# Attention and covariance gate on eight cores: where the staging of transposed pairs and the small loads stand

### Which function is being tuned?

```python
def _L0_conv_ref(x, gamma):              # p: channels x pixels, q its transpose
    s = jnp.einsum('bcn,bnd->bcd', p, q)
    m = jax.nn.softmax(s, axis=-1)
    n = jnp.einsum('bnc,bcd->bnd', q, m)
    ...
    out = gamma * n_new + xp
def _L1_conv_ref(x, w1, b1, w2, b2):     # CROP = 48, ITER_N = 5, M = 48 * 48
    x_sub = x[:, oh:oh + ch, ow:ow + cw, :]
    xs = x_sub.reshape(b, c, M)
    ...
    cov = jnp.einsum('bcm,mn,bdn->bcd', xs, I_hat, xs)
    ... # Newton-Schulz square root y of cov / trace(cov), times sqrt(trace(cov))
    y = jnp.mean(y, axis=-1).reshape(b, 1, 1, c)
    y = jax.nn.relu(_conv2d_same(y, w1, b1))
    y = jax.nn.sigmoid(_conv2d_same(y, w2, b2))
    return y * x
x = x + _L0_conv_ref(_gn(x), L0_conv_gamma)      # _gn: group norm, 32 groups
x = x + _L1_conv_ref(_gn(x), L1_conv_w1, L1_conv_b1, L1_conv_w2, L1_conv_b2)
```

### What was edited?

All 40 pairs outside the crop are staged for DMA transposes; the transposes of the first four by PE go. Their staging stands in the stages "rank" and "max". The E step of "sw" goes, and four E steps stand between crop units, after units 3, 5, 8 and 10, in place of three behind the last. The eight S steps of "cov" and "casm" and the two of "crop" become eight in "covs", ahead of the waits for the covariance; two S steps move from "w2" into "last", with two more. The loads of the two biases stand behind the weights' loads, and gamma's behind all of x. Three more groups have their column sums on DVE, and the fold of these sums stands after the last group.

```diff
-DVE_SUMS = tuple(range(1, 25, 2))
+DVE_SUMS = tuple(range(1, 30, 2))
-FOLD_AFTER = 28
+FOLD_AFTER = GROUPS - 1
-CHAIN = [("asm", "RRRRRR", GRAM_BANKS), ("rank", "RRTT", MAX_BANKS), ("max", "TT", MAX_BANKS), ("sw", "E", TP_BANKS),
-         ("crop", "SSEEE", CROP_BANKS), ("cov", "SSSSEE", TP_BANKS), ("casm", "SSSSEE", COV_BANKS), ("norm", "SS", ROOT_BANKS)]
+CHAIN = [("asm", "RRRRRR", GRAM_BANKS), ("rank", "RRSS", MAX_BANKS), ("max", "SS", MAX_BANKS),
+         ("crop3", "E", CROP_BANKS), ("crop5", "E", CROP_BANKS), ("crop8", "E", CROP_BANKS), ("crop10", "E", CROP_BANKS), ("covs", "S" * 8, ()),
+         ("cov", "E", TP_BANKS), ("casm", "EEE", COV_BANKS), ("norm", "SS", ROOT_BANKS)]
-CHAIN += [("w1", "SSEE", ROOT_BANKS), ("w2", "SSEE", ROOT_BANKS), ("gate", "EE", ROOT_BANKS), ("last", "EE", ROOT_BANKS)]
+CHAIN += [("w1", "SSEE", ROOT_BANKS), ("w2", "EE", ROOT_BANKS), ("gate", "EE", ROOT_BANKS), ("last", "EESSSS", ROOT_BANKS)]
...
-                if i == 7:
-                    sp.dma_start(b1c[:, :], ...
-                    sp.dma_start(b2c[:, :], ...
-                    sp.dma_start(gam[:, :], ...
+            sp.dma_start(gam[:, :], gamma.rearrange("(a n) -> a n", a=1).broadcast_to([P, 1])).then_inc(gamma_in, 16)
             for gr in KEPT:
...
             sp.dma_start(w2c, tap2).then_inc(weights_in, 16)
+            sp.dma_start(b1c[:, :], ...
+            sp.dma_start(b2c[:, :], ...
+            for s in range(len(OTHER_PAIRS) // 2):
+                t0 = 2 * OTHER_PAIRS[2 * s]
                 sp.wait_ge(sl_done, 2 * s + 2)
                 sp.dma_start_transpose(...).then_inc(turned[s % STAGES], 16)
...
             def s_step(n, i):                      # ACT
-                if i // 2 >= STAGES:
+                if i // 2 < STAGES:
+                    act.wait_ge(turned_kept, 16 * KEEP)
+                else:
                     act.wait_ge(turned[(i // 2) % STAGES], 16 * (i // 2 // STAGES))
                 copy(staged(i)[:, :, 0:C], xs[:, t0:t0 + 2, :]).then_inc(sh_done, 1)
...
+            fill("covs")                           # ACT
             act.wait_ge(e["cov"], 1)
...
+            fill("covs")                           # DVE
             pieces("cov", ("c0e", "c1e", "cu0", "cu1"))
...
             pe.wait_ge(e["wsp"], 1)
-            fill("sw")
+            pe.wait_ge(turned_kept, 16 * KEEP)
             pe.wait_ge(e["Q"], 1)
...
             for i in range(1, len(CROPMM)):
                 crop_product(i)
-            fill("crop")
+                fill_after_unit(i)                 # PE and ACT: fill(f"crop{i}") where it is a stage
...
+                is_turned(EARLY_PAIRS[i])          # PE: waits for this pair's DMA transpose, if it has one
                 product(step_banks[BANK_OF[n]], EARLY_PAIRS[i], wsp).then_inc(early_ps, 1)
```

More of the change, by code:

```diff
@@ L45 @@
 CROP_PAIRS = [c * (CT // 2) + i for c in CROP_CHUNKS for i in range(CT // 2)]
-T_PAIRS, STAGED_PAIRS = OTHER_PAIRS[:4], OTHER_PAIRS[4:]
 STAGES = 4
-DVE_SUMS = tuple(range(1, 25, 2))
+DVE_SUMS = tuple(range(1, 30, 2))
 PE_SUMS = tuple(g for g in range(GROUPS) if g not in DVE_SUMS)
-FOLD_AFTER = 28
+FOLD_AFTER = GROUPS - 1
 QUADRANT = 32
@@ L68 @@
 ROOT_BANKS = TP_BANKS + ("ROW", "MAT")
-CHAIN = [("asm", "RRRRRR", GRAM_BANKS), ("rank", "RRTT", MAX_BANKS), ("max", "TT", MAX_BANKS), ("sw", "E", TP_BANKS),
-         ("crop", "SSEEE", CROP_BANKS), ("cov", "SSSSEE", TP_BANKS), ("casm", "SSSSEE", COV_BANKS), ("norm", "SS", ROOT_BANKS)]
+CHAIN = [("asm", "RRRRRR", GRAM_BANKS), ("rank", "RRSS", MAX_BANKS), ("max", "SS", MAX_BANKS),
+         ("crop3", "E", CROP_BANKS), ("crop5", "E", CROP_BANKS), ("crop8", "E", CROP_BANKS), ("crop10", "E", CROP_BANKS), ("covs", "S" * 8, ()),
+         ("cov", "E", TP_BANKS), ("casm", "EEE", COV_BANKS), ("norm", "SS", ROOT_BANKS)]
 CHAIN += [(f"n{i}", "SSE", ROOT_BANKS) for i in range(6)] + [(f"v{i}", "SSE", ROOT_BANKS) for i in range(4)]
-CHAIN += [("w1", "SSEE", ROOT_BANKS), ("w2", "SSEE", ROOT_BANKS), ("gate", "EE", ROOT_BANKS), ("last", "EE", ROOT_BANKS)]
+CHAIN += [("w1", "SSEE", ROOT_BANKS), ("w2", "EE", ROOT_BANKS), ("gate", "EE", ROOT_BANKS), ("last", "EESSSS", ROOT_BANKS)]
 def steps_of(chain):
-    n, plan, kinds = 0, {}, {"R": 0, "T": 0, "E": 0, "S": 0}
+    n, plan, kinds = 0, {}, {"R": 0, "E": 0, "S": 0}
     for stage, kinds_here, _ in chain:
@@ L82, in steps_of @@
             n, kinds[kind] = n + 1, kinds[kind] + 1
-    assert [kinds[k] for k in "RTS"] == [len(RING_PAIRS), len(T_PAIRS), len(STAGED_PAIRS)], kinds
+    assert [kinds[k] for k in "RS"] == [len(RING_PAIRS), len(OTHER_PAIRS)], kinds
     return plan, kinds["E"]
@@ L108 @@
 BANK_OF, BANK_BEFORE = banks_of(CHAIN)
-LAST_R, LAST_T = (max(i for stage in ("asm", "rank", "max") for _, k, i in STEPS[stage] if k == kind) for kind in "RT")
-EARLY_PAIRS = (T_PAIRS + CROP_PAIRS)[:EARLY]
-LATE_PAIRS = (T_PAIRS + CROP_PAIRS)[EARLY:] + STAGED_PAIRS
+IN_ORDER = OTHER_PAIRS[:4] + CROP_PAIRS + OTHER_PAIRS[4:]
+EARLY_PAIRS, LATE_PAIRS = IN_ORDER[:EARLY], IN_ORDER[EARLY:]
 WARM_UP = 24
@@ L218, in build @@
         x_in = [sem(f"x_in{i}") for i in range(len(LOADS))]
-        weights_in, small_in = sem("weights_in"), sem("small_in")
+        weights_in, small_in, gamma_in = sem("weights_in"), sem("small_in"), sem("gamma_in")
         pool_const, dve_const = sem("pool_const"), sem("dve_const")
@@ L222, in build @@
         accd_done = sem("accd_done")
-        t_done, hT_done, lT_done = sem("t_done"), sem("hT_done"), sem("lT_done")
         r_done, r_copied = sem("r_done"), sem("r_copied")
@@ L258, in both_rows @@
             return row[:, :].rearrange("p (a c) -> p a c", a=1).broadcast_to([P, 2, C])
-        def split_x(q):
-            both = xs[:, 2 * q:2 * q + 2, :].bitcast(f16)
-            return both[:, :, 0:C], both[:, :, C:2 * C]
         def ns_bank(i, product, m, columns):
@@ L309, in _ @@
             sp.dma_start(w2c, tap2).then_inc(weights_in, 16)
-            for s in range(len(STAGED_PAIRS) // 2):
-                t0 = 2 * STAGED_PAIRS[2 * s]
+            sp.dma_start(b1c[:, :], b1.rearrange("(k p) -> p k", p=P),
+                         allow_slow_non_contiguous=True).then_inc(small_in, 16)
+            sp.dma_start(b2c[:, :], b2.rearrange("(k p) -> p k", p=P),
+                         allow_slow_non_contiguous=True).then_inc(small_in, 16)
+            for s in range(len(OTHER_PAIRS) // 2):
+                t0 = 2 * OTHER_PAIRS[2 * s]
                 sp.wait_ge(sl_done, 2 * s + 2)
@@ L371, in _ @@
             copy = lambda o, i: nc.scalar.activation(o, i, ACT.Copy)
[L373 to L376, removed]
             def e_step(n, i):
@@ L389, in s_step, with fill_after_unit @@
             def s_step(n, i):
-                t0 = 2 * STAGED_PAIRS[i]
-                if i // 2 >= STAGES:
+                t0 = 2 * OTHER_PAIRS[i]
+                if i // 2 < STAGES:
+                    act.wait_ge(turned_kept, 16 * KEEP)
+                else:
                     act.wait_ge(turned[(i // 2) % STAGES], 16 * (i // 2 // STAGES))
                 copy(staged(i)[:, :, 0:C], xs[:, t0:t0 + 2, :]).then_inc(sh_done, 1)
-            fill = filling(R=r_step, T=t_step, E=e_step, S=s_step)
+            fill = filling(R=r_step, E=e_step, S=s_step)
+            def fill_after_unit(i):
+                if f"crop{i}" in STEPS:
+                    fill(f"crop{i}")
             for gr in range(GROUPS):
@@ L488, in link @@
                 dve.wait_ge(link_sem, links[0])
[L490 to L493, removed]
             def s_step(n, i):
-                t0 = 2 * STAGED_PAIRS[i]
+                t0 = 2 * OTHER_PAIRS[i]
                 dve.wait_ge(sh_done, i + 1)
                 tt(staged(i)[:, :, C:2 * C], xs[:, t0:t0 + 2, :], staged(i)[:, :, 0:C], ALU.subtract).then_inc(sl_done, 1)
-            fill = filling(T=t_step, S=s_step)
+            fill = filling(S=s_step)
             def column(dst, per_group):
@@ L615, in _ @@
             link(v.reciprocal(rden[:, :], den[:, :]))
-            dve.wait_ge(small_in, 3 * 16)
+            dve.wait_ge(gamma_in, 16)
             link(stt(out=acol[:, :], in0=rden[:, :], scalar=gam[:, 0:1], in1=r0col[:, :], op0=ALU.mult, op1=ALU.mult))
@@ L746, in _ @@
             dve.wait_ge(e["h1ps"], 1)
+            dve.wait_ge(small_in, 2 * 16)
             link(tt(hid[:, 0, :], COL[:, C_H:C_H + KB], b1c[:, :], ALU.add))
@@ L771, in _ @@
             tt(wf[:, :, 1, :], V[:, :, :], wf[:, :, 0, :], ALU.subtract).then_inc(e["q"], 1)
+            fill("last")
             dve.wait_ge(e["beta"], 1)
@@ L798, in free_bank, with is_turned @@
                     _, kind, i = ALL_STEPS[before]
[L799 to L808, removed]
+                    pe.wait_ge(dict(R=r_copied, E=early_done)[kind], i + 1)
+            def is_turned(q):
+                if q in OTHER_PAIRS:
+                    s = OTHER_PAIRS.index(q) // 2
+                    pe.wait_ge(turned[s % STAGES], 16 * (s // STAGES + 1))
             def r_step(n, i):
```

(20 more changed lines are left out.)

### What does the profiler show before the change?

The page is one execution under the profiler, slowest core; times in us unless marked ns, Lnnn a source line. Parts: engine busy times, 40 slices in busy tenths (PEclk is TensorE's granted clock), DMA queues, the critical chain, the costliest instruction groups (busy, mean ns, idle before and its releaser), DMA issues.

```text
span 225.1 us, 3692 instructions; the slowest of 8 cores (220.5 to 225.1 us)
## 1 busy us (share of the span) xinstructions
PE 201.1 (89%) x1468; PEld 141.9 (63%) x1468; DVE 166.3 (74%) x299; ACT 102.4 (45%) x153; POOL 41.4 (18%) x48
## 2 busy tenths in 40 slices
PE   2778969999999869987999199999999999999991
PEld 2334423444445757523759078899998888888881
DVE  4579959999922988798917956666667999995451
ACT  4345536756702594699909457778652000000000
POOL 2000000000000101100000101000007999996000
PEclk9999996999999999999999769999999999999999
DMA  7999599999999940000040699999996999999995
GB/s 175 272 314 333 209 316 325 346 330 298 208 206 191 188 120 3 0 1 0 3 93 0 125 180 210 208 204 154 225 166 124 371 337 343 336 347 340 352 361 205
DMA packets 62817, 47.95 MB, mean 213 GB/s; under 512 B 55632, under 2 KB 56144, under 8 KB 61136
## 3 DMA queue, kind: packets, MB, share of 16 engines
q1 hardware_dynamic: 60928, 40.90, 72.9%
q10 hardware_dynamic: 1872, 6.82, 8.7%
HBM read 17.30 MB, written 16.78 MB: 151 GB/s over the span
## 4 chain that ended last, share of the span: by engine, by line
PE 51%; DVE 8%; ACT 5%; issue 1%; DVEq 0%
PE TP L824 15%; PE G L824 8%; PE ROW L824 6%; PE X L824 4%; PE G L841 4%; PE MAT L824 4%; ACT parts L371 2%; DVE kept L498 2%; PE COL L849 2%; PE X L841 2%; ACT kept L429 2%; PE G L957 2%; PE G L958 1%; DVE parts L660 1%; PE ROW L855 1%; DVE kept L658 1%
## 5 line engine op out<-in xcount | busy, mean ns | idle before, releaser
L895 PE MATMUL G<-parts 128*128 128x512 f16 x96 | 37.7, 393 | 1.5 <-DVE parts L550 1.5
L371 ACT ACTIVATE parts<-xs 128x1024 f16<-128x1024 f32 x24 | 24.5, 1052 | 22.4 <-DMA xs<-in_x 19.8
L550 DVE TENSOR_TENSOR parts<-xs,parts 128x1024 f16<-128x1024 f32 x24 | 28.4, 1219 | 7.8 <-ACT parts L371 7.8
L896 PE MATMUL G<-parts 128*128 128x384 f16 x96 | 32.1, 335 | 0.0
L371 ACT ACTIVATE kept<-xs 128x512 f16<-128x512 f32 (+1 forms) x44 | 28.4, 701 | 7.2 <-DMA xs<-kept 3.6
L498 DVE TENSOR_TENSOR kept<-xs,kept 128x512 f16<-128x512 f32 x36 | 23.0, 687 | 4.4 <-ACT kept L371 3.8
L365 POOL TENSOR_TENSOR xs<-xs,kept 128x512 f32<-128x512 f32 x14 | 17.8, 1271 | 29.6 <-ACT xs L371 29.6
L824 PE MATMUL TP<-wsp,xs 128*128 128x256 f16 x180 | 21.8, 272 | 0.0
L895 PEld LDWEIGHTS G<-parts 128*128 128x128 f16 x96 | 9.6, 100 | 15.6 <-issue 4.6
L824 PEld LDWEIGHTS TP<-wsp,xs 128*128 128x128 f16 x180 | 17.6, 99 | 2.6
L824 PE MATMUL G<-wf,xs 128*128 128x256 f16 x156 | 18.2, 273 | 0.0
(11 more groups left out here) (241 smaller groups left out, 342.3 us busy)
## 6 DMA issues: line engine op xcount, KB each, us to landing
xs<-in_x SPq DMA_DIRECT2D x13, 1024.0 KB, 22.6
out<-xs SPq DMA_DIRECT2D x18, 512.0 KB, 7.8
out<-xs ACTq DMA_DIRECT2D x13, 512.0 KB, 8.5
xs<-in_x SPq DMA_DIRECT2D x6, 512.0 KB, 8.7
kept<-in_L_conv_w SPq DMA_DIRECT2D x2, 256.0 KB, 3.6
out<-xs SPq DMA_DIRECT2D x2, 256.0 KB, 3.4
xs<-kept SPq DMA_TRANSPOSE x26, 5.1
b1c<-in_L_conv_b SPq DMA_DIRECT2D x1, 1.0 KB, 20.3
```

What stands on the lines that cost most here:

```text
L371: copy = lambda o, i: nc.scalar.activation(o, i, ACT.Copy)
L550: tt(half_of(gr)[:, :, C:2 * C], x_g, half_of(gr)[:, :, 0:C], ALU.subtract).then_inc(l_done, 1)
L895: mm(G0[:, :], h[:, 0:P], h, **io)
L896: last = mm(G1[:, 0:3 * P], h[:, P:C], h[:, P:2 * C], **io)
```

### How long did it take before?

| what | before |
|---|---|
| time, median of 3 runs | 227.4 us (226.94 to 227.93) |
| time of the profiled execution | 227.06 us |
| span of its slowest core (core 3) | 225.1 us |
| PE busy | 201.1 us (89%) |
| DVE busy | 166.3 us (74%) |
| ACT busy | 102.4 us (45%) |
| ACT copy of a product, `xs<-TP`, mean of 21 | 680 ns |
| DVE column sum of a group, `accd<-accd,xs`, mean of 12 | 1217 ns |

### What was predicted before the run?

Bound by Gram products fed by loads until about 70 us, then chains across PE, ACT and DVE, with PE and DMA both full from 126 us; terms sum to -9.3, so 218.3 us, range 214.5 to 222.5.

### Did it help?

The kernel now needs 1.9% more time.

The change made the kernel slower: 232.17 us (median of four runs, 230.43 to 248.34) against 227.67 us (226.94 to 228.03); ratio 1.0191, 95% interval 1.0135 to 1.0246. The run of 248.34 us, in which two cores ran at a mean granted clock of 0.856, is left out of the ratio; the other three took 230.43 to 233.26 us. The profiled execution is the longest of these three, 233.26 us, with a span of 231.3 us on core 6; the other cores took 223.9 to 228.9 us.

The account below looks back on a forecast made before the run.

Parts of the forecast that it names:

- The late pairs cost PE the same: In the late pairs near the end: PE's cost there was taken as unchanged, so no gain or loss was counted.
- Transposes start earlier, so DMA should not take the gain back: At the end: 20 transposes, then stores, still nearly fill DMA, but earlier transposes should let the gain stand; no size given.
- the transposes through PE leave the chain: Weights and crop: these transposes and the product ahead of the statistics leave the chain, staged subtractions stay on DVE: -0.6.
- three products of 1.31 us end last ahead of the square root: Ahead of the square root: eight subtractions of 4.81 us go, but these three products then end last: -4.
- -0.4 for the covariance: One of two products leaves the 2.62 us piece, but DVE's eight subtractions may end about 1 us after the products.
- the loads: Small loads behind x end about 2 us idle and 1.5 us clock loss; three column sums leave PE; DVE caps: -4.
- the crop units: ACT bounds the crop units, and four copies of about 0.55 us come between them: +2.1.
- the square root at full clock: Without PE's idle time ahead, the square root's first products no longer take 3.76 us against a later set's 1.73: -2.4.
- the small loads do not delay the staged transposes: Ahead of the staged transposes: the 20.3 us to landing was mostly queueing behind x; if it recurs, about 229 us.

### Why was the prediction wrong?

The forecast was 218.3 us, 9.3 us faster; the kernel became 1.9% slower. (Its terms do add up to -9.3, but from the 227.4 us that it had this gives 218.1.) The main cause, shown by moving it alone: four staging steps (an ACT copy and a DVE subtraction each) now stand behind the final weights, ahead of DVE's work on the late pairs and beside POOL's scaling of the early ones. Moving them ahead of the final weights, into the stage "w2" where two of them stood before, and nothing else, took the ratio to the kernel before from 1.0191 to 0.9957, 5.3 us. The second cause, also shown alone: TensorE fell to half clock behind two waits of about 4 us, of which the change opened one and lengthened the other. Filling these with products that nobody reads took the ratio from 1.0191 to 1.0044, 3.3 us; both edits together reached 0.9811, 8.6 us.

- "The late pairs cost PE the same" is the step that failed: it put the stretch of late pairs and stores at nothing. PE's products do cost the same (1.31 us a pair), but the stretch grew by 9.0 us, because DVE, not PE, opens it, and the stores close it. The forecast priced no staged subtraction there. The four took 6.40 us, and 2.50 us when POOL's scaling was held back until they were done, so 3.9 us were contention. (With that edit the ratio was 1.0117; its interval, 1.0065 to 1.0169, overlaps that of the change, so its gain in time is not shown.) POOL's own operations beside them took 1.59 to 1.72 us instead of 1.27. DVE's subtraction reads both operands from SBUF. Its work on the late pairs, which has one operand in PSUM, took 0.67 to 0.69 us beside POOL. The Trainium skill (GPSIMD Engine Reference, 8. Key points) says that POOL shares its SBUF interfaces with DVE and contends with DVE instructions that have two SBUF inputs; the trace agrees: such a subtraction took 1.60 us on average beside POOL and 0.62 us without.
- "Transposes start earlier, so DMA should not take the gain back" failed with it. The last two transposes could not start before DVE had made their halves, so the DMA engines stood nearly idle from 164 to 172 us (shares 0.25 and 0.00), and the first store of the late pairs was issued at 178.95 us instead of 173.99. From 179 us on the engines were full until the last slice, so the stores could not catch up: 7.3 of the 9.0 us lie behind PE's last product. The forecast had seen that they are nearly full, but had looked for the danger in the transposes, not in a late first store.
- That the transposes through PE leave the chain, priced at -0.6, saw work leave PE and not what this does to its clock. That work had stood in the wait for the weights, where PE's longest idle time was 1.63 us. Without it PE was idle for 3.96 us, the granted clock was 0.50 in the next window, and the stretch to the crop grew by 1.8 us. Likewise the three early products that had stood behind the last crop unit: with them between the units PE waited 4.10 us there, and the row sum and the first covariance products ran at half clock. That stretch, which the forecast put at nothing, grew by 3.2 us. With the unread products the two stretches took 16.6 and 8.0 us, against 17.0 and 7.8 before the change. On one core of the change's own profiled execution the clock stayed at 1.00 behind the second wait, and the stretch took 8.0 us there too. The Trainium skill (TensorE: Matmul & The Clock Gate, What's actually happening) names the two levels, 1.2 and 2.4 GHz, by how busy TensorE has lately been; the pairs of products at 0.85 and 0.43 us agree with the levels. The forecast had counted the clock where it would be won back, and not asked where a new gap would open.
- That three products of 1.31 us end last ahead of the square root (-4, and -0.4 for the covariance) was too large by about 1.9 us (-2.5 measured). The three products did end last on PE. But ACT copies them ahead of its scaling of the covariance, so 0.47 us of copy and 1.09 us of scaling came behind them. This is read from the chain of waits and was not tried alone.
- Right were the loads (-4 forecast, -4.6 measured), the crop units (+2.1 and +1.5), the square root at full clock (-2.4 and -2.2; the rows that the forecast shows give 2.0 of its 2.4), and that the small loads do not delay the staged transposes: a bias's load landed in 3.2 us instead of 20.3.
- What is left with both causes taken away is 4.3 us faster, not 9.3. In that kernel the late products start 8.7 us earlier than before the change, near the forecast, but the stretch behind is 3.2 us longer, all of it behind PE's last product. The sync engine waits 6.3 us for the last stores instead of 3.2. Late transposes and the first stores overlap there, on DMA engines that are full at first (110 GB/s in the window at 164 us), and at the end they are only partly busy for longer than before (4.6 us with shares of 0.41 and less, instead of 2.1 us below 0.5). Why the stores end later was not tried.

### What carries over to other kernels?

When work moves off a busy engine, look at what it filled: here the work taken out of PE's waits had kept its clock up, and unread products in its place gave 3.3 us back. Price an operation by where it will stand: a DVE subtraction of two SBUF operands took 1.60 us beside POOL and 0.62 us alone. Where the last stage is bound by stores, the first store's time counts, so work that can be done earlier should not stand in front of it.

### What did the runs show of the hardware?

A DVE subtraction of 128x512 with both operands in SBUF took 0.62 us each in a row of four alone, and 1.60 us beside POOL's multiplications and additions, which themselves went from 1.27 to between 1.59 and 1.72 us. With one operand in PSUM, DVE's operations of the same size kept 0.67 to 0.69 us beside POOL. With products that nobody reads in two waits of about 4 us, the granted clock stayed at 1.00 where it had fallen to 0.50. Without them one of the eight cores kept 1.00 behind a wait of 3.76 us, while another, after 3.65 us, did not. With three loads of 1 KB or less among loads of 1 MB the DMA share was 0.71 and 0.68 in the windows at 20 and 24 us; with them moved behind, it was 1.00 in both, and the Gram sums came 4.6 us earlier. The column sums that moved to DVE at the same time were not tried apart.
